# Maximum passes spread evenly, experts' last products a step later, weighted sum in groups of two

### What does this kernel compute?

```python
x = x + conv3x3(groupnorm(x))                       # x: (8, 64, 56, 56), f32
t = tokens(x)                                       # (8, 3136, 64)
n = layernorm(t)
q, k, v = n @ Wq.T + bq, n @ Wk.T + bk, n @ Wv.T + bv
t = t + softmax(q @ k.T / sqrt(64)) @ v             # one head of 64 over 3136 keys, each image apart
n = layernorm(t)
probs = softmax(n @ gate_w + gate_b)                # 16 experts
dispatch = top 2 of probs, scaled to sum 1
t = t + sum_e dispatch[e] * ((silu(n @ w1[e]) * (n @ w2[e])) @ w3[e])   # hidden 128
```

### What was edited?

Three things. The maximum passes become one list over the chunks: the last steps of a chunk already hold 1, 4 or 5 first passes of the chunk after the next, so that most steps have one pass; `max_part` becomes two buffers. The last products of a pair (`down`) move from 5 steps after the pair's first step to 6 (the fifth pair's stay), and stand last in their step. The weighted sum goes in groups of two key tiles at every odd step from step 5 on, where it went in groups of four at every fourth; the last five key tiles of a chunk go in step 1 of the next, as they did.

```diff
-    ((0, 1, "fx"), (1, 3, "hidden"), (2, 4, "gated"), (4, 0, "turn"), (5, 2, "down")))
+    ((0, 1, "fx"), (1, 3, "hidden"), (2, 4, "gated"), (4, 0, "turn"), (min(6, 21 - 4 * g), 5, "down")))
-MAXIMA = (1, 2, 2, 2) + 15 * (1,) + (2, 2, 2)
-MAXIMA_FEW = 21 * (1,)
-MAXIMA_ROUTING = (2, 2, 2, 2) + 13 * (1,)
+def early(n):
+    return (4, 1, 5, 1, 5, 1, 5)[n % CHUNKS] if 2 <= n < ALL else 0
-        max_part = sb("max_part", [WIDE, FULL + 1, CHUNKS])
+        max_part = [sb(f"max_part{p}", [WIDE, FULL + 1, CHUNKS]) for p in range(2)]
...
-                    if m >= 2:
+                    if before >= 2:
                         pe.wait_ge(s["max_red"], ONE + before - 1)
...
-            def weigh(n, u, first):
+            def weigh(n, u, first, many=2):
-                for i in range(first, KEY_TILES if first == LAST_GROUP else first + GROUP):
+                for i in range(first, KEY_TILES if first == LAST_GROUP else first + many):
...
-                    if at.ahead:
-                        maxima(at.n + 1, at.next_u, range(done, min(done + 1, reach)))
+                    now = maxima_at[i] if at.ahead else ()
+                    for n, m in now[0:1]:
+                        maxima(n, n // CHUNKS, (m,))
                     first = i - 1 - GROUP
-                    if i % GROUP == 1 and first >= 0 and at.attends:
+                    if i % 2 == 1 and 0 <= first < LAST_GROUP and at.attends:
                         weigh(at.n, at.u, first)
                     if i == 1 and at.active("post"):
                         weigh(at.index("post"), at.batch("post"), LAST_GROUP)
-                    if at.ahead:
-                        maxima(at.n + 1, at.next_u, range(min(done + 1, reach), reach))
-                        done = reach
+                    for n, m in now[1:]:
+                        maxima(n, n // CHUNKS, (m,))
...
+def max_passes(at):
+    mine = [(at.n + 1, m) for m in range(early(at.n + 1), passes(at.n + 1))]
+    many, ahead = len(mine), early(at.n + 2)
+    if at.c == 0 or at.routes is not None:
+        counts = 5 * [2] + (many - 10) * [1] + ahead * [1]
+    elif many <= at.max_to - 1:
+        counts = many * [1] + ahead * [1]
+    else:
+        twice = many - at.max_to
+        counts = [1, 1] + twice * [2] + (many - 2 - 2 * twice) * [1] + [ahead // 4, (ahead + 2) // 3 - ahead // 4, ahead // 2]
+    mine += [(at.n + 2, m) for m in range(ahead)]
+    at_step = [0]
+    for many in counts + (KEY_TILES - len(counts)) * [0]:
+        at_step.append(at_step[-1] + many)
+    return [mine[first:last] for first, last in zip(at_step, at_step[1:])]
```

More of the change, by code:

```diff
@@ L1077, in reduces @@
                     here = queries_of(n, j)
-                    v.tensor_reduce(max_part[0:here.stop - here.start, j, kb:kb + 1],
+                    v.tensor_reduce(max_part[n % 2][0:here.stop - here.start, j, kb:kb + 1],
                                     ps_m[(passes_before(n) + m) % 2][0:here.stop - here.start, 0:CHUNK], AX.X, ALU.max).then_inc(s["max_red"], 1)
@@ L1085, in max_total @@
                 if n % CHUNKS % 2:
-                    v.tensor_reduce(max_neg[:, FULL + 1:], max_part[:, 0:FULL, :], AX.X, ALU.max, negate=True).then_inc(s["maxneg_ready"], 1)
+                    v.tensor_reduce(max_neg[:, FULL + 1:], max_part[n % 2][:, 0:FULL, :], AX.X, ALU.max, negate=True).then_inc(s["maxneg_ready"], 1)
                 elif n % CHUNKS < CHUNKS - 1:
-                    v.tensor_reduce(max_neg[:, 0:FULL + 1], max_part[:], AX.X, ALU.max, negate=True).then_inc(s["maxneg_ready"], 1)
+                    v.tensor_reduce(max_neg[:, 0:FULL + 1], max_part[n % 2][:], AX.X, ALU.max, negate=True).then_inc(s["maxneg_ready"], 1)
                 else:
                     last = slice(0, CHUNK - FULL * WIDE)
-                    v.tensor_reduce(max_neg[last, FULL:FULL + 1], max_part[last, FULL:FULL + 1, :], AX.X, ALU.max, negate=True)
-                    v.tensor_reduce(max_neg[:, 0:FULL], max_part[:, 0:FULL, :], AX.X, ALU.max, negate=True).then_inc(s["maxneg_ready"], 1)
+                    v.tensor_reduce(max_neg[last, FULL:FULL + 1], max_part[n % 2][last, FULL:FULL + 1, :], AX.X, ALU.max, negate=True)
+                    v.tensor_reduce(max_neg[:, 0:FULL], max_part[n % 2][:, 0:FULL, :], AX.X, ALU.max, negate=True).then_inc(s["maxneg_ready"], 1)
             def attended(at):
@@ L1280, in body @@
                 codes_at = {4: 0, 5: 1, 9: 2, 13: 3, 17: 4} if coded is not None else {}
-                done = 0
+                maxima_at = max_passes(at) if at.ahead else ()
                 codes_link = Link(dve, s["rt_link"], (coded or 0) * 25 + 12)
@@ L1285, in body @@
                 for i in range(at.steps()):
-                    if at.ahead:
-                        reach = max_reach(at, i)
-                        reduces(at.n + 1, range(done, reach))
-                        done = reach
+                    for n, m in maxima_at[i] if at.ahead else ():
+                        reduces(n, (m,))
                     for step, stage, name in STEPS:
@@ L1698, in _ @@
             iterations(body)
-def max_reach(at, i):
-    few = passes(at.n + 1) == BOTH
-    return sum((MAXIMA if not few else MAXIMA_FEW if at.routes is None else MAXIMA_ROUTING)[:i + 1])
+def max_passes(at):
[9 more added lines that the diff above has]
+    mine += [(at.n + 2, m) for m in range(ahead)]
+    assert sum(counts) == len(mine) and len(counts) <= KEY_TILES, (at.n, counts, len(mine))
+    at_step = [0]
+    for many in counts + (KEY_TILES - len(counts)) * [0]:
+        at_step.append(at_step[-1] + many)
+    return [mine[first:last] for first, last in zip(at_step, at_step[1:])]
 INPUTS = ["x", "L0_conv_weight", "L1_attn_Wq", "L1_attn_bq", "L1_attn_Wk", "L1_attn_bk", "L1_attn_Wv", "L1_attn_bv",
```

### What did one profiled run look like?

The page is one execution under the profiler, slowest core; times in us unless marked ns, Lnnn a source line. Parts: engine busy times, 40 slices in busy tenths (PEclk is TensorE's granted clock), DMA queues, the critical chain, the costliest instruction groups (busy, mean ns, idle before and its releaser), DMA issues.

```text
span 2905.0 us, 46697 instructions
## 1 busy us (share of the span) xinstructions
PE 2590.2 (89%) x13821; PEld 1667.6 (57%) x13821; DVE 1832.6 (63%) x5227; ACT 1305.0 (45%) x2985; POOL 1024.3 (35%) x1097
## 2 busy tenths in 40 slices
PE   4799999999999999999999999999999999996873
PEld 2455555566656566566665666566665656553662
DVE  3566676657675666666775767676766766663432
ACT  1244434354544445454454445454454445442442
POOL 2021115200343136321653135330644135455665
PEclk8799999999999999999999999999999999997876
DMA  2133101111112122121212122211221112111432
GB/s 62 32 70 82 46 21 46 43 34 37 52 48 53 41 54 64 51 53 37 69 51 52 38 55 65 56 46 40 61 54 53 26 47 56 51 50 47 116 97 53
DMA packets 226556, 152.97 MB, mean 53 GB/s; under 512 B 100240, under 2 KB 216720, under 8 KB 226320
## 3 DMA queue, kind: packets, MB, share of 16 engines
q1 hardware_dynamic: 192208, 98.97, 12.8%
q0 software_dynamic: 31456, 48.03, 6.8%
q10 hardware_dynamic: 2656, 2.98, 0.4%
HBM read 83.92 MB, written 65.27 MB: 51 GB/s over the span
## 4 chain that ended last, share of the span: by engine, by line
PE 62%; DVE 12%; issue 7%; POOL 3%; ACT 2%; DMA 1%; SPq 0%; POOLq 0%; ACTq 0%; DVEq 0%
PE ps_o L1441 16%; PE ps_s L1429 8%; PE ps_m L1401 8%; PE ps_s L1430 6%; PE ps_x L1588 5%; PE ps_z L1603 4%; DVE max_part L1078 3%; PE ps_z L1467 3%; PE ps_z L1573 2%; PE ps_s L1588 2%; POOL got L765 2%; PE ps_y L1520 1%; PE ps_y L1504 1%; PE ps_x L1596 1%; DVE got L1264 1%
## 5 line engine op out<-in xcount | busy, mean ns | idle before, releaser
L1078 DVE TENSOR_REDUCE max_part<-ps_m 128x1 f32<-128x448 f32 x1400 | 853.8, 621 | 660.5 <-PE ps_m L1401 641.1
L923 ACT ACTIVATE prob<-ps_s 128x448 f32<-128x448 f32 x1400 | 755.1, 543 | 882.2 <-PE ps_s L1430 859.4
L1441 PE MATMUL ps_o<-prob,v_s 128*64 128x448 f32 x2800 | 635.1, 562 | 0.0
L1429 PE MATMUL ps_s<-q_a,k_a 128*128 128x448 f32 x1400 | 597.3, 427 | 16.0 <-issue 11.1
L1401 PE MATMUL ps_m<-k_a,q_a 128*128 128x448 f32 (+3 forms) x1600 | 555.1, 374 | 59.5 <-DVE max_part L1078 48.8
L1430 PE MATMUL ps_s<-q_b,k_a 128*128 128x448 f32 x1400 | 515.1, 368 | 0.0
L744 POOL DMA_INDIRECT sorted_x<-xn,slot x448 | 433.3, 967 | 203.2 <-issue 158.6
L765 POOL DMA_INDIRECT got<-sorted_y,slot x448 | 430.0, 960 | 192.5 <-issue 122.9
L783 POOL TENSOR_TENSOR ln_s<-ln_s,minus_half 112x4 f32<-112x4 f32 x56 | 58.0, 1036 | 1224.5 <-DVE ln_s L988 1169.3
L1401 PEld LDWEIGHTS ps_m<-k_a,q_a 128*128 128x128 f32 (+1 forms) x1600 | 297.6, 192 | 204.1 <-DVE max_part L1078 127.6
L1429 PEld LDWEIGHTS ps_s<-q_a,k_a 128*128 128x128 f32 x1400 | 266.4, 190 | 233.6 <-issue 206.8
(11 more groups left out here) (186 smaller groups left out, 2972.2 us busy)
## 6 DMA issues: line engine op xcount, KB each, us to landing
fx<-sorted_x SPq DMA_DIRECT2D x43, 384.0 KB, 3.6
sorted_y<-fy SPq DMA_DIRECT2D x42, 320.0 KB, 3.0
xh<-in_x SPq DMA_DIRECT2D x96, 126.0 KB, 2.7
fx<-sorted_x SPq DMA_DIRECT2D x47, 256.0 KB, 2.8
sorted_x<-fy POOLq DMA_DIRECT2D x28, 320.0 KB, 6.0
sorted_x<-xn,slot POOLq DMA_INDIRECT x448
got<-sorted_y,slot POOLq DMA_INDIRECT x448
x_now<-in_x SPq DMA_DIRECT2D x112, 56.0 KB, 2.3
```

What stands on the lines that cost most here:

```text
L923: a.activation(prob[(at.n * KEY_TILES + i) % PROBS][:], ps_s[(at.n * KEY_TILES + i) % 2][:, 0:CHUNK], ACT.Exp).then_inc(s["p_ready"], 1)
L1078: v.tensor_reduce(max_part[0:here.stop - here.start, j, kb:kb + 1], ps_m[(passes_before(n) + m) % 2][0:here.stop - here.start, 0:CHUNK], A ...
L1429: t.matmul(ps_s[t_of % 2][:, 0:CHUNK], k_a[p][:, keys], high, start=True, stop=False)
L1441: t.matmul(ps_o[side:side + CHANNELS, 0:CHUNK], v_s[u % 2][:, i, :], prob[(n * KEY_TILES + i) % PROBS][:], start=(i < 2), stop=(i >= KEY_T ...
```

### How fast was the old version?

| | us |
|---|---|
| time, median of 3 runs (2892.29 to 2898.83) | 2895.27 |
| profiled execution: its own time | 2906.78 |
| profiled execution: its span in the trace | 2905.0 |
| TensorE matmuls busy | 2590.2 (89%) |
| VectorE busy | 1832.6 (63%) |
| ScalarE busy | 1305.0 (45%) |
| GpSimd busy | 1024.3 (35%) |

### Faster or slower?

Run time went down by 1.6%.

The kernel after takes 2850.15 us (median of 8 runs, 2844.95 to 2852.34) against 2896.6 us before (8 runs on the same chips): a ratio of 0.9838, 95% interval 0.9828 to 0.9849, or 46 us.

The account below looks back on a forecast made before the run. TensorE was taken to bound the kernel between prologue and tail. The terms -110 us (last products), +19 and +40 us (extra groups) and -20 us (maximum passes) summed to about -70 us: 2825 us, range 2765 to 2885.

Parts of the forecast that it names:

- the experts' last products: Last products of expert pairs, moved behind a weighted-sum group: four of five pairs save some 0.6 us, 45 chunks, about -110 us.
- the smaller groups of the weighted sum: Five extra groups a chunk, about 0.35 us each alone: +19 us in 11 chunks without experts, +40 us in the others.
- the maximum passes: An even stream of maximum passes and two buffers should remove half the waits for VectorE's maxima: -20 us.
- the listed waits of TensorE for the maxima: Waits for VectorE's maxima: 16.3 us in a 1000 us window, some 41 us over the 2542 us stage.
- the price of what stays behind: A pair's four first products alone take 0.57 us; last products following other plain f32 work take 0.38 us.
- the forecast's rival: Every extra group pays 0.35 us in 56 chunks, moved products wait on their addresses: about 2970 us; slower by over 0.2%: 0.12.

### Why was the prediction right in sum and wrong in its terms?

Forecast were 2825 us in a range of 2765 to 2885, from three terms: -110 us for the experts' last products, +59 us for the smaller groups of the weighted sum, -20 us for the maximum passes. Measured were 2850.15 us. The direction and the range held, but the terms were the wrong way round, and that the sum came out only 25 us off is luck: the first term was some 100 us too large, the last 48 us too small and the middle one 32 us too large a cost, and these errors cancel.

**The main cause of the gain is the even stream of maximum passes.** Alone it took the kernel from 2900.46 to 2832.65 us, 68 us, where the forecast had 20. The step that failed was to take the listed waits of TensorE for the maxima (about 41 us in the stage) and halve them. With the stream alone these listed waits fell from 48.8 to 34.9 us in the whole trace, less than the forecast had; the rest of the gain is not in the list. What two passes in a step really cost was read afterwards from the length of the steps: ahead of a chunk with 28 passes, steps 19 and 20 took 1.95 and 3.24 us, and 1.04 and 2.25 us with one pass (0.20 us of each difference is the moved pass itself). Two passes fill both PSUM buffers, and the reductions that empty them start 0.54 us apart at best where a pass holds TensorE 0.20 us; where the experts run, VectorE also has some 1.6 us of other work in its queue at that point (combining experts' rows), so TensorE stands still behind work that has nothing to do with maxima. Another 0.52 us a chunk came from step 1, where a pass no longer stands between the weighted sum and the convolution. And part of the gain is clock: in the profiled executions the low level of TensorE's clock (granted 0.5) cost 40.6 us of the main stage before and 17.1 us with the stream alone; by the granted clock of all executions, 0.9554 against 0.9585 on average, the difference is nearer 12 us. That VectorE's pace does this was tested with TensorE's program unchanged: halving the reductions in the steps with two passes brought the kernel before from 2901.34 to 2858.14 us, 43 us. What remains to the stream's 68 us, some 25 us, belongs to the order of the passes (step 1) and to waits that halving doesn't remove; it was not split further.

**The experts' last products gave 16 us, not 110.** Moved alone they brought 2900.46 to 2884.08 us, and in the finished change 6 us, which is within noise. The failing step was the price of what stays behind: the forecast took the first products of a pair at 0.57 us once the last ones were gone, from a step where they follow other work, and the last ones at some 0.4 us in a merged group. In the trace of the kernel after the last products do take 0.47 us, but the first ones, now alone behind a maximum, still hold TensorE for 1.14 us, with a wait of 0.20 us in front that no other engine ends. Together that is 1.61 us instead of 1.76 for the pair that was read. On average even less was saved: with the late products alone, the steps that the last products of the first three pairs left and those that they joined took 14.01 us a chunk together where they took 14.04 before: what the first such step lost (1.93 to 1.43 us) came back in the next (2.46 to 2.90). So the 16 us aren't the shorter detour that was forecast, and where they come from is open; the low level of the clock cost 12 us less in that profile. The list of TensorE's waits that no other engine ends has 18.9 us over 90 cases before the first products, where the kernel before listed none. In the source the expert's w1 and w2, which these products move through the array, are addressed by a register; that this is what they wait for, as the forecast's rival had it, is only argued.

**The smaller groups cost 26.5 us, where +59 was forecast**, and they cost it although alone they gain. Putting groups of four back into the finished change gave 2823.64 us. Their price in TensorE time was sized right: without them TensorE is busy 2521.0 us, with them 2578.2, 57 us or 0.20 us for each of the 280 extra groups. What the forecast put at nothing is the idle time that they give back. The forecast's rival was that each extra group pays its full price even in front of the pair's transposes, as a change of column width drains the array like a change of type. The drain came true: a group of two took 0.90 us before the f32r scores, 0.90 us before plain f32 last products and 0.91 us before plain f32 transposes, all of 128 columns, against four records of 0.187 us, 0.75 us. The Trainium skill states the rule in "TensorEngine Tiling (Array Packing)", section Tiling Modes: changing the tiling mode, not just the tile, drains TensorE. The traces agree: behind the same 64-column sum the 64-column convolution follows without that gap, a sum of nine records holding TensorE 1.56 us (9 x 0.187 = 1.68, the last one overlapped). The rival's 98 us did not: at 0.35 us for every group it charged more than the 0.20 us measured, since many groups stand beside other plain f32 work and share the entry or the exit with it (that last is argued, not tested). And smaller groups also even out the demand on VectorE: in the finished change idle time is 270 us with groups of two and 301 us with groups of four, so 31 of the 57 us come back. In the old order, where more of that idle time was there to win (315 us before, 262 with the groups of two alone), this outweighed the price: alone the groups of two took 2900.46 to 2887.82 us. The stream and the small groups mend the same wait, and only one of them costs work: 68 and 13 us alone, they gave 45 us together (2901.34 to 2856.2, with the last products at their old step).

So the whole change is 46 us faster because the stream brings 68, the late products a few, and the groups of two take some 25 back; the fastest median is that of the change without them, 2823.64 us, though its interval overlaps that of the stream alone (2832.65 us).

What stays open is which waits bring the clock down. In the kernel before a wait of 1.19 us on VectorE's queries (ending at 408.82 us) was followed by the low level from about 411 us on, scores then starting 0.37 us apart instead of 0.20; in the kernel after a wait of 1.48 us at the same place (ending at 396.85) was not, nor was one of 1.20 us with the halved reductions. The sums of low clock are from one profiled execution of each kernel.

### What carries over to other kernels?

A producer with two buffers should not hand over two results in one step when its consumer has other work queued: count the consumer's whole queue in that step, not only the time of the operation that empties the buffer. A list of waits shows only part of what waiting costs a pipelined engine; compare the lengths of the steps as well. Two changes that mend the same wait don't add up; once one has mended it, take out the other if it costs the limiting engine work, and measure the change without each of its parts. When work is moved away from an operation, price what stays behind from a place where it stands alone in the same way, not from where it runs best, and add up the step that it left and the step that it joins.

### What did the runs show of the hardware?

- A change of column width in plain f32 cost TensorE 0.15 us by itself: a sum of two key tiles on 64 columns took 0.90 us before 128-column plain f32 products and 0.91 us before 128-column transposes, against 0.75 us for its four records of 0.187 us. Before f32r scores, where width and type both change, it took 0.90 us as well.
- Two key tiles in the two 64-column halves overlap (2800 records of 563 ns on average kept TensorE busy for 684.9 us), and an unpaired one overlaps the convolution's 64 columns: nine records of the sum took 1.56 us with the convolution right behind, ten took 2.40 us (1255.10 to 1257.50) when a 128-column pass followed.
- Products whose moving operand (an expert's w1 or w2) is addressed at run time waited about 0.2 us on nothing that another engine does, 90 times (18.9 us), after the last products had been moved away from in front of them.
- VectorE's length of work changed TensorE's clock: with TensorE's program the same and some reductions halved, the low level cost 16.1 us of the stage instead of 40.6 in one profiled execution of each, and the granted clock of the whole span was 0.957 to 0.961 in four executions, against 0.953 to 0.958 in seven before.
